# A decoder layer on one core: from the last attention weights to the results in one flat order, with the routing weights spread by DMA

## The edit

- The six late loads no longer wait for the end of the attention; the shared and router weights come in one tile `shw`, and POOL splits them during the attention (times 64) into two f16 parts.
- Everything from unit 57 of the attention's weights on is one written order for each engine. The norm is done for batches 0 to 5 together, then 6, then 7. The features are f16 parts `fth` and `ftl` besides `ftb`, and the logits and the shared expert are three f16 products in place of one f32 product.
- The routing weights are one bfloat16 table of 8 x 1024. It is copied to PSUM and back, written to device memory, and 18 transfers spread its rows over the partitions into `wide` (11 tiles of 128 x 1024 bfloat16, 2.75 MB), counted in three groups of up to four tiles. The spreading matmuls go.
- The second multiplication of a tile is POOL's (`weigh_hidden`), from `wide`. `hu` has ten buffers, in the space of `et`. PE does gate and up up to five tiles ahead of the down products; the two groups of tokens have accumulators of their own.

```diff
+        wide = fb("wide", [P, WT, B * T], BF16)
...
-        ft = fb("ft", [P, CH, B * T], F32)
+        fth = fb("fth", [P, CH, B * T], F16)
+        ftl = fb("ftl", [P, CH, B * T], F16)
...
+        shw = fb("shw", [P, CH, 2 * NI + NE], F32)
+        shh = fb("shh", [P, CH, 2 * NI + NE], F16)
+        shl = fb("shl", [P, CH, 2 * NI + NE], F16)
...
+        combs = fb("combs", [P, B, NE], BF16)
+        combt = fb("combt", [NE, B * T], BF16)
...
+        hs = et[0:NIH, 0].rearrange("p r a n -> p (r a n)").rearrange("p (g i n) -> p g i n", g=G, i=2)
+        hu = et[:, 1:4].rearrange("p g r a n -> p (g r a n)")[:, 0:HR * TOK].rearrange("p (k n) -> p k n", k=HR)
...
+        comb_mem = nc.dram_tensor("comb_mem", (NE, B * T), BF16).ap()
+        spread_in = [sem("spread_in%d" % w) for w in range(3)]
...
-            sp.wait_ge(xdone, B)
-            for dst, name in ((sgt, "shared_gate_t"), (sut, "shared_up_t"), (rwt, "router_t")):
-                sp.dma_start(dst[:], d[name].rearrange("(c p) n -> p c n", p=P)).then_inc(ffn_loaded, 16)
+            sp.wait_ge(v_ready, 2 * B)
+            for hh in range(2):
+                sp.wait_ge(k_stack[hh], B)
+            for c0, c1, name in ((0, NI, "shared_gate_t"), (NI, 2 * NI, "shared_up_t"), (2 * NI, 2 * NI + NE, "router_t")):
+                sp.dma_start(shw[:, :, c0:c1], d[name].rearrange("(c p) n -> p c n", p=P)).then_inc(ffn_loaded, 16)
             sp.dma_start(sdt[:], d["shared_down_t"].rearrange("(c p) n -> p c n", p=NIH)).then_inc(ffn_loaded, 16)
             sp.dma_start(iota8[:], d["iota8"]).then_inc(ffn_loaded, 16)
-            sp.dma_start(spread[:], d["spread"]).then_inc(ffn_loaded, 16)
+
+            sp.wait_ge(comb_rows, 1)
+            sp.dma_start(comb_mem, combt[:]).then_inc(comb_out, 16)
+            sp.wait_ge(comb_out, 16)
+            for w in range(WT):
+                p0 = 0
+                while p0 < P:
+                    e = (w * P + p0) // NI
+                    p1 = min(P, (e + 1) * NI - w * P)
+                    sp.dma_start(wide[p0:p1, w], comb_mem[e].partition_broadcast(p1 - p0)).then_inc(spread_in[w // 4], 16)
+                    p0 = p1
...
+            def split_shared(n):
+                c = n % 2
+                pool.wait_ge(ffn_loaded, 16 * 5)
+                need(pool, shared_split, (0, 1, 3)[n // 2] + (c if n >= 2 else 0))
+                if n < 2:
+                    g.tensor_scalar(shw[:, c], shw[:, c], WSCALE, None, ALU.mult).then_inc(shared_split, 1)
+                elif n < 4:
+                    g.tensor_copy(shh[:, c], shw[:, c]).then_inc(shared_split, 1)
+                else:
+                    g.tensor_tensor(shl[:, c], shw[:, c], shh[:, c], ALU.subtract).then_inc(shared_split, 1)
 
             def weigh(b):
...
+                elif w >= 2:
+                    split_shared(w - 2)
                 split_max(2 * w - 1)
...
-            for w in range(B + 2):
+            for w in range(B):
                 batch_step(w)
 
-
-            for b in range(B):
+            def keep_norm(b):
                 pool.wait_ge(xn_done, 2 * B + b + 1)
                 g.tensor_tensor(x1[:, b], x1[:, b], xn[:, b], ALU.add).then_inc(acc_step, 1)
 
+            def weigh_hidden(n):
+                pool.wait_ge(gated, n + 1)
+                pool.wait_ge(spread_in[n % WT // 4], spread_all[n % WT // 4])
+                need(pool, down_done, n - 2 - (n - 3 >= WT - 1))
+                if n - 3 >= WT - 1:
+                    pool.wait_ge(f_psum, 2)
+                g.tensor_tensor(he[:, n % 3], wide[:, n % WT, n // WT * TOK:(n // WT + 1) * TOK], hu[:, n % HR], ALU.mult).then_inc(he_done, 1)
...
-            norm_act(act, 3, slice(0, B))
-            for b in range(B):
+            def feature_high(b):
                 act.wait_ge(ft_psum, b + 1)
-                cols = slice(b * T, (b + 1) * T)
-                s.activation(ft[:, :, cols], bank[b % 2][:, 0:H].rearrange("p (c t) -> p c t", c=CH), ACT.Copy).then_inc(ft_sb, 1)
-                act.wait_ge(ft_sb, b + 1)
-                s.activation(ftb[:, :, cols], ft[:, :, cols], ACT.Copy).then_inc(ftb_sb, 1)
...
+                s.activation(fth[:, :, b * T:(b + 1) * T], bank[2 + b % 2][:, 0:H].rearrange("p (c t) -> p c t", c=CH), ACT.Copy).then_inc(ft_act, 1)
+
+            def feature_bf16(b):
+                act.wait_ge(ft_psum, b + 1)
+                s.activation(ftb[:, :, b * T:(b + 1) * T], bank[2 + b % 2][:, 0:H].rearrange("p (c t) -> p c t", c=CH), ACT.Copy).then_inc(ft_act, 1)
...
+                s.activation(expl[:], logit[:], ACT.Exp).then_inc(lg_exp, 1)
...
+            def shared_sig(n):
                 act.wait_ge(sh_psum, n + 1)
                 need(act, sh_h, n - 1)
-                s.activation(sigf[:, n % 2], psum[0:NIH, 4 + n % 2, :], ACT.Sigmoid).then_inc(sh_sig, 1)
...
+                s.activation(sigf[:, n % 2], psum[0:NIH, 4 + (n + 1) % 2, :], ACT.Sigmoid, scale=1.0 / WSCALE).then_inc(sh_sig, 1)
...
+            def feature_low(b):
+                dve.wait_ge(ft_act, 2 * b + 2)
+                cols = slice(b * T, (b + 1) * T)
+                v.tensor_tensor(ftl[:, :, cols], bank[2 + b % 2][:, 0:H].rearrange("p (c t) -> p c t", c=CH), fth[:, :, cols], ALU.subtract).then_inc(ft_low, 1)
 
             def shared_h(n):
                 dve.wait_ge(sh_sig, n + 1)
-                v.tensor_tensor(hs[:, n // 2, n % 2], psum[0:NIH, 6 + n % 2, :], sigf[:, n % 2], ALU.mult).then_inc(sh_h, 1)
...
-            dve.wait_ge(lg_psum, 1)
-            dve.wait_ge(ffn_loaded, 96)
...
-            v.scalar_tensor_tensor(out=comb[:], in0=expl[:], scalar=CSCALE, in1=hot[:, 0], op0=ALU.mult, op1=ALU.mult).then_inc(route, 1)
...
-            v.tensor_copy(combs[:, :, 0], comb[:]).then_inc(comb_split, 1)
-            dve.wait_ge(comb_split, 1)
-            v.tensor_tensor(combs[:, :, 1], comb[:], combs[:, :, 0], ALU.subtract).then_inc(comb_split, 1)
-            shared_h(3)
...
+                v.tensor_tensor(combs[:], expl[:], hot[:, 0], ALU.mult).then_inc(comb_split, 1)
...
-                need(dve, he_done, n - 1)
-                v.tensor_tensor(hu[:, n % 2], psum[:, 6 + n % 2, :], sig[:, n % 2], ALU.mult).then_inc(gated, 1)
-
-            def weigh(n):
-                dve.wait_ge(gated, n + 1)
-                dve.wait_ge(cb_psum, n + 1)
-                need(dve, down_done, n - 2 - (n - 3 >= WT - 1))
-                if n - 3 >= WT - 1:
-                    dve.wait_ge(f_psum, 2)
-                v.tensor_tensor(he[:, n % 3], psum[:, 2 + n % 2, :], hu[:, n % 2], ALU.mult).then_inc(he_done, 1)
-
...
+                need(dve, he_done, n - HR + 1)
+                v.tensor_tensor(hu[:, n % HR], psum[:, 6 + (n + 1) % 2, :], sig[:, n % 2], ALU.mult).then_inc(gated, 1)
+
+            def add_ffn(gr, jj):
+                bs = slice(gr * NB + 2 * jj, gr * NB + 2 * jj + 2)
+                dve.wait_ge(f_psum, 2 * gr + jj + 1)
+                dve.wait_ge(acc_step, gr * NB + 2 * jj + 2)
+                v.tensor_tensor(x1[:, bs], x1[:, bs], psum[:, 2 * gr + jj, :].rearrange("p (j n) -> p j n", j=2), ALU.add).then_inc(result, 1)
...
-            for b in range(B):
+            def turn_features(b):
                 pe.wait_ge(xn_done, 2 * B + b + 1)
-                need(pe, ft_sb, b - 1)
+                if b < 2:
+                    pe.wait_ge(e_done, UNITS)
+                else:
+                    pe.wait_ge(ft_low, b - 1)
                 for c in range(CH):
-                    mm = t.transpose(bank[b % 2][:, c * P:(c + 1) * P], xn[:, b, c * P:(c + 1) * P], ident[:])
+                    mm = t.transpose(bank[2 + b % 2][:, c * P:(c + 1) * P], xn[:, b, c * P:(c + 1) * P], ident[:])
                 mm.then_inc(ft_psum, 1)
...
+            def logits(b):
+                pe.wait_ge(ft_low, b + 1)
+                pe.wait_ge(shared_split, 6)
+                o = bank[1][:, b * NE:(b + 1) * NE]
                 for c in range(CH):
-                    mm = t.matmul(bank[2][:, b * NE:(b + 1) * NE], ft[:, c, b * T:(b + 1) * T], rwt[:, c, :], start=(c == 0), stop=(c == CH - 1))
-            mm.then_inc(lg_psum, 1)
-            pe.wait_ge(ftb_sb, B)
+                    hi, lo = fth[:, c, b * T:(b + 1) * T], ftl[:, c, b * T:(b + 1) * T]
+                    t.matmul(o, hi, shh[:, c, 2 * NI:], start=(c == 0), stop=False)
+                    t.matmul(o, hi, shl[:, c, 2 * NI:], start=False, stop=False)
+                    mm = t.matmul(o, lo, shh[:, c, 2 * NI:], start=False, stop=(c == CH - 1))
+                if b == B - 1:
+                    mm.then_inc(lg_psum, 1)
...
             def shared_up(n):
                 cols = slice(n // 2 * TOK, (n // 2 + 1) * TOK)
-                rows = slice(n % 2 * NIH, (n % 2 + 1) * NIH)
-                need(pe, sh_h, n - 1)
-                for c in range(CH):
-                    t.matmul(psum[0:NIH, 4 + n % 2, :], sgt[:, c, rows], ft[:, c, cols], start=(c == 0), stop=(c == CH - 1))
-                for c in range(CH):
```

(274 more changed lines are left out.)

193 lines of the change are left out of this document (95 added, 98 removed).

## The computation

```python
x = x + delta_attention(layernorm(x))           # 8 x 128 tokens, 256 wide
x = x + cross_attention(layernorm(x), ctx)      # 16 heads of 8 over the 256 features
f = layernorm(x).reshape(1024, 256)
shared = (sigmoid(f @ shared_gate.T) * (f @ shared_up.T)) @ shared_down.T       # inner width 176
weights = softmax(f @ router_w.T)               # 8 experts
comb = weights kept for the two largest of each token, 0 elsewhere
xb = f.astype(bfloat16)                         # and the experts' weights
he = sigmoid(einsum('nh,eih->nei', xb, w_gate)) * einsum('nh,eih->nei', xb, w_up)
routed = (comb[:, :, None] * einsum('nei,ehi->neh', he, w_down)).sum(axis=1)
out = x + layernorm(x) + shared + routed
```

## The kernel as it stood

| | |
|---|---|
| time, median of 3 | 932.38 us (931.39 to 947.98) |
| the profiled execution | 929.73 us, span 927.9 us |
| busy, share of the span | PE 91%, DVE 79%, ACT 71%, POOL 64% |
| granted PE clock from 830 to 840 and 840 to 850 us | 0.50, 0.50 (POOL busy 7.61 us of the first, 0 of the second) |
| 850 to 860, 860 to 900 | 0.87, 1.00 |
| 900 to 910, 910 to 928 | 0.66, 0.99 |
| last batch's attention added to `x1` | begun at 831.15 us on POOL, 0.72 us long |
| last tile weighted (`he`) | from 921.80 us on, two tiles in 1.28 us (the `he` of the last but one and of the last) |

### Profiler output for the unedited kernel

The page is one execution under the profiler, slowest core; times in us unless marked ns, Lnnn a source line. Parts: engine busy times, 40 slices in busy tenths (PEclk is TensorE's granted clock), DMA queues, the critical chain, the costliest instruction groups (busy, mean ns, idle before and its releaser), DMA issues.

```text
span 927.9 us, 22696 instructions
## 1 busy us (share of the span) xinstructions
PE 844.4 (91%) x7808; PEld 566.2 (61%) x7808; DVE 733.4 (79%) x1220; ACT 659.0 (71%) x1036; POOL 592.0 (64%) x720
## 2 busy tenths in 40 slices
PE   3567999999999999999999999999997999958887
PEld 2235777777777777777777777777762334325443
DVE  6577899889998999889988999897668589943455
ACT  3357888888888888888888888887433467753222
POOL 6349898898988988989889898868502133232000
PEclk9979999999999999999999999999995599986999
DMA  7110000100001001000010000000005000000000
GB/s 203 57 55 26 13 25 13 36 25 12 23 13 32 23 11 34 23 11 23 11 34 23 11 23 11 1 2 1 1 1 94 1 2 1 2 18 10 1 23 24
DMA packets 30354, 22.09 MB, mean 24 GB/s; under 512 B 3031, under 2 KB 29335, under 8 KB 30172
## 3 DMA queue, kind: packets, MB, share of 16 engines
q1 hardware_dynamic: 27547, 16.89, 6.4%
q0 software_dynamic: 2752, 4.49, 2.3%
HBM read 23.01 MB, written 1.05 MB: 26 GB/s over the span
## 4 chain that ended last, share of the span: by engine, by line
PE 83%; DVE 6%; ACT 4%; issue 4%; DMA 1%; POOL 1%; SPq 1%; DVEq 0%; POOLq 0%; ACTq 0%
PE psum L1455 17%; PE psum L1518 6%; PE psum L1619 6%; PE psum L1860 4%; PE psum L1587 4%; PE psum L1598 3%; PE psum L1543 3%; PE psum L1472 3%; PE psum L1471 3%; PE psum L1473 3%; PE psum L1699 2%; PE psum L1536 2%; PE psum L1502 2%; PE psum L1546 2%; PE psum L1676 2%
## 5 line engine op out<-in xcount | busy, mean ns | idle before, releaser
L1141 DVE SCALAR_TENSOR_TENSOR y<-psum,cwh,y 128x508 f32<-128x508 f32 (+2 forms) x384 | 281.7, 740 | 18.1 <-ACT y L777 9.1
L520 POOL TENSOR_TENSOR ct<-lm,levels 128x256 f16<-128x256 f32 x224 | 150.6, 704 | 4.5 <-DVE lm L1152 4.5
L506 POOL TENSOR_TENSOR sql<-sq,sqh 128x1024 f16<-128x1024 f32 x32 | 68.4, 2138 | 78.6 <-ACT sqh L834 50.1
L777 ACT ACTIVATE y<-psum,cwh 128x512 f32<-128x512 f32 x128 | 99.3, 776 | 13.4 <-PE psum L1455 13.4
L950 ACT ACTIVATE et<-psum 128x1024 f32<-128x1024 f32 x64 | 64.6, 1025 | 30.9 <-PE psum L1843 30.8
L1304 DVE TENSOR_REDUCE mx<-psum 128x4 f32<-128x1024 f32 x64 | 75.7, 1217 | 11.9 <-PE psum L1818 11.6
L1455 PE MATMUL psum<-xth,whi 128*128 128x512 f16 x256 | 78.3, 388 | 3.1 <-DVE y L1141 1.8
L1455 PE MATMUL psum<-xtl,whi 128*128 128x512 f16 x256 | 78.0, 387 | 0.0
L1455 PE MATMUL psum<-xth,wlo 128*128 128x512 f16 x256 | 77.5, 385 | 0.0
L1471 PE MATMUL psum<-woh,vth 128*128 128x256 f16 x256 | 70.5, 276 | 2.2 <-DVE y L1141 2.2
L1472 PE MATMUL psum<-wol,vth 128*128 128x256 f16 x256 | 70.5, 275 | 0.0
(11 more groups left out here) (221 smaller groups left out, 2326.4 us busy)
## 6 DMA issues: line engine op xcount, KB each, us to landing
wraw<-in_L_attn_Wv SPq DMA_DIRECT2D x32, 128.0 KB, 2.3
wo<-in_L_attn_Wo SPq DMA_DIRECT2D x16, 256.0 KB, 2.8
wraw<-in_L_attn_Wk SPq DMA_DIRECT2D x16, 128.0 KB, 2.2
wraw<-in_L_attn_Wq SPq DMA_DIRECT2D x16, 128.0 KB, 2.2
x<-in_x SPq DMA_DIRECT2D x8, 128.0 KB, 5.1
maskrow<-in_mask_row POOLq DMA_DIRECT2D x1, 1024.0 KB, 4.6
xt<-in_ctx SPq DMA_DIRECT2D x1, 1024.0 KB, 5.3
out<-x SPq DMA_DIRECT2D x8, 128.0 KB, 1.8
```

The lines of the kernel that those rows point to most:

```text
L520: g.tensor_tensor(dst, src, pick.unsqueeze(1).to_broadcast([P, NB, T // (2 * m), m]), ALU.mult).then_inc(masked[l], 1)
L777: s.activation(y[:, n], ubank[n % 2].rearrange("p (j t) -> p j t", j=NB), ACT.Identity, scale=cwh[:, (a.c // 2) % 2, n, TAPS - 1:TAPS], bi ...
L1141: v.scalar_tensor_tensor(out=y[:, n, :, sh:], in0=u[:, :, 0:T - sh], scalar=cwh[:, (a.c // 2) % 2, n, TAPS - 1 - sh:TAPS - sh], in1=y[:, n ...
```

## On the chip

The kernel now needs 4.9% less time.

| | before | after |
|---|---|---|
| time, median | 935.52 us (931.39 to 947.98, 4 runs) | 885.83 us (883.78 to 896.49, 4 runs) |
| ratio, 95% interval | | 0.9506 (0.940 to 0.961) |
| the profiled execution | 929.73 us, span 927.9 us | 886.04 us, span 884.2 us |

The account below looks back on a forecast made before the run. Predicted 905 us, range 892 to 921: bound before by a chain to the routing rows, then a loop where PE waits for DVE; rows at 857, spread 866 to 877, last tile 897, then 5.4 us and 2 us more.

Parts of the forecast that it names:

- DVE's two multiplications per tile: Old loop: PE waits for DVE, which multiplies twice per tile, about 1.9 us per tile and 42 us for 22.
- some 30 us of POOL's work: New loop: POOL's multiplications at about 1.25 us with waits, plus three more additions, about 30 us for 22 tiles.
- PE's 1.42 us per tile: New loop: PE keeps 0.88 + 0.54 = 1.42 us per tile and loses the spread matmul.
- 31 us from 866 to 897: New loop: first third of the spread landed at about 866, last tile weighted at about 897.
- the copy of the rows at 857 us: End of the chain behind the attention: routing rows copied out at about 857 us instead of 868.9.
- 905: Whole kernel: the predicted time in us, range 892 to 921; chance of faster by over 2% 0.75.
- the term that was mis-sized: Chain up to the routing rows: late loads off it, six batches normalized early, 3-pass shared expert; rows at about 857.
- the lower PE clock: Chain up to the routing rows: part of it was priced at the lower PE clock; no separate size given.
- The added costs: Behind the rows: 2 us for the memory write, spread by 18 transfers landing from about 866 to 877, two table switches.
- POOL's multiplication: New loop: costs what POOL's 512-element operation of the same types costs, 1.163 us, about 1.25 with its waits.
- The strongest way to slower: Spread at a third of the rate: last third near 900, end near 940 us; slower by over 2% had chance 0.05.

## Afterwards

### Why the prediction was too slow

**The main cause of the outcome.** Behind the attention's last maximum the new kernel takes 37.2 us less (75.3 instead of 112.5). In the loop over the 22 expert tiles, from the first weighed tile to the last, 51.8 us became 26.8: PE has less work there, busy for 24.9 us instead of 46.0, and the written order lets it do that work almost without waits. From that maximum to the copy of the routing rows 52.5 us became 32.8, by the norm in three groups, the earlier loads, the f16 products and the order together. With the old code up to the last shared product and the new loop behind it the kernel took 910.7 us and its way behind the maximum 95.0 us, so the loop with the spread is worth 17.5 us and the stretch ahead of it 19.7. The spread of the routing weights through memory took 7.1 us back: 9.8 us between the copy's start and the first weighed tile instead of 2.7. The end took 0.4 us more. The rest of the 43.7 us between the two profiled spans lies ahead of the maximum, in the attention, which in eight traces took 109 to 115 us with the old code and 109 to 123 with the new. That part is not the change's.

**The loop: its end right, its reason half wrong.** The forecast said that DVE's two multiplications per tile, for which PE waits, made the old pace of 1.9 us, and that moving one to POOL would leave some 30 us of POOL's work and PE's 1.42 us per tile. These are PE's rows for one old tile (start us, us, what, and PE's wait before it), then the stretch of the weighed tiles before and after (us, busy us and count of PE, PEld, DVE, ACT, POOL, then the granted PE clock, DMA share, GB/s):

```profile
880.45 0.38 PE L1959 MATMUL psum<-combt,spread 16*128 16x512 f16 x1
880.76 0.61 PE L1973 MATMUL psum<-wdb,he 128*128 128x256 bf16 x4
881.21 0.59 PE L1945 MATMUL psum<-ftb,wgb 128*128 128x512 bf16 x2
881.64 0.59 PE L1945 MATMUL psum<-ftb,wub 128*128 128x512 bf16 x2
882.53 0.38 PE L1959 MATMUL psum<-combt,spread 16*128 16x512 f16 x1 [0.29 <-DVE he L1396]
...
870.60:923.10 52.50, 45.96 (x215) 23.66 (x213) 28.27 (x45) 11.95 (x20) 0.00 (x0) 0.93 0.03 11
...
851.50:879.40 27.90, 24.86 (x145) 14.77 (x148) 13.07 (x20) 9.81 (x17) 26.88 (x25) 0.94 0.27 70
```

PE was busy for 46.0 of the old 52.5 us, so it was near its own limit. Its wait for DVE was 0.29 us, in every second tile. The spreading product holds PE for 0.31 us per tile (880.45 to 880.76). The new pace is 1.30 us where PE sets it, so by estimate about half of the 0.6 us gained per tile is the spreading product gone from PE, and half the waits. No run kept the spreading product in the new order to show this. After, POOL was busy for 26.9 of the 27.9 us, as the forecast had it, and PE's last two down products waited 0.6 and 0.5 us for it.

But it isn't POOL that pays. With DVE doing both multiplications from the spread tile, weighing two tiles behind the gate, the loop took 25.8 us and the kernel 888.1 us against 885.8; with DVE weighing four tiles behind the gate, it took 66.6 us; with POOL multiplying but gate and up only one tile ahead of the down products, 45.1 us and the kernel 910.3. What must come with it is the order: how many tiles share the ring of down product, gate and up, sigmoid, gate and weighing, about 3.5 us round with DVE and 4.1 with POOL at full clock. One tile in the ring gives 3.49 us per tile, two about 2.1, and once enough are in it the work of the busiest engine is the limit. The old order let two tiles into its ring, with the spreading product in it, and a round took 3.81 us.

**Half of the loop's gain was not in the sum.** The old loop held work that is not a tile's: the step from the second weighed tile to the third was 5.5 us, that between the two groups of tokens 11.65 us (897.01 to 908.66), against the usual 1.9. That is 13.3 us of its 51.8. The first held a shared down product of 16 matmuls, 3.7 us. In the second PE waited 3.0 us for DVE to add up the first group's output, since both groups used the same accumulators, and then did the other shared down product in 5.8 us, at a clock of 0.66 from 900 to 910 us. After, the groups have accumulators of their own, one shared down product stands ahead of the rows (3.5 us on the chain to them) and the other in the wait for the spread, and no step of the loop holds them. The forecast multiplied 22 tiles by 1.9 us and left them out, and still came near, since it priced the new loop as a length of its own: 31 us from 866 to 897, measured 27.9 from the first weighing's start to the last one's end.

**The step that failed: the copy of the rows at 857 us.** It ended at 842.7, 14.3 us sooner, and that is most of the 19 us by which 905 missed. 4.5 us of it had passed before the last addition to `x1`, which began at 826.6 us and not at 831.1; that is luck, since the attention's time differs between executions without the change. The other 9.8 are the term that was mis-sized, the chain behind it, from the last addition to the copy's start: 36.8 us before, forecast at 25, measured at 15.1, and 15.0 to 15.1 in three other runs that kept that stretch. Before, 6.6 us of logits and all four parts of the shared expert's first products (849.5 to 864.9 us) stood on that chain. After, only two parts do (832.4 to 837.7): the other two, which don't need the last batches, fill PE's wait for their attention and norm. The forecast also put part of the chain at the lower PE clock, which was 0.50 from 830 to 850 us in the old trace. The clock was 1.00 from 820 to 840, in a stretch where PE was busy for 18.1 of 20 us. With all eight batches normalized after the last addition PE waited 5.0 and 3.2 us, the clock was 0.50 from 820 to 837, and from the last maximum to the copy it took about 10 us more; that run doesn't part the waits from the clock. That the idle wait alone lowers the clock is not shown: filled with dead products in the old kernel, the wait ran at full clock, and the clock fell right behind it, to 0.51 from 838 to 852 us.

**The logits had no price of their own.** The f32 logits of the kernel before took 6.6 us for 32 products at the low clock. The new ones, 48 products in f16 with 8 columns each, follow each other at 25 ns (30 of them begin between 830.12 and 830.85 us), so they cost 1.2 us, some 5 us less. The Trainium skill, "TensorE: Matmul & The Clock Gate", section "Wait — 56ns, not 53.3ns?", says that starts of very small matmuls come no closer than about 25 ns; the trace agrees, with 25.2 ns.

**The added costs were right.** Writing the rows and bringing the first third of 2.75 MB to the partitions was forecast at 9 us and took 8.8; POOL's multiplication, priced at 1.163 us from an operation of the same size though not, as the forecast had it, of the same types, took 1.164. The strongest way to slower, a spread at a third of its rate, did not come: from 850 to 855 us it moved 253 GB/s, and its traffic had ended by 858 us, less than 7 us behind the first third, where the forecast had 11. PE waited only 1.6 and 0.5 us for the first two tiles, since gates and a shared down product filled the time. One reading was off: the last old tile was weighed at 923.1 us and not at 922.5, so 4.8 us stand behind it and not 5.4, as after the change.

### What to carry to other kernels

In a loop over tiles that goes round several in-order queues, add up one round of the ring and divide it by the number of tiles that the written order lets into it: moving work to another engine helps only once that is below the busiest engine's work per tile, and there it is work taken off the busiest engine that counts. Before an old pace is multiplied by the number of tiles, look for steps that are longer than the pace, since work done once per group can be moved into a wait outside the loop. A low granted clock in the rows of the old kernel is a cost that may go with the waits around it, so price work that fills such a stretch at both levels.

### What the runs showed of the hardware that I had not expected

- The granted PE clock fell to 0.50, that is 1.2 GHz, for 15 us inside dense attention work (800 to 815 us, PE busy 14.7 of 15 us), after a wait of 0.73 us, in the changed kernel. The kernel with DVE weighing two tiles behind the gate, the same code up to there, ran at 0.50 there too. Two others of that code, DVE weighing four tiles behind and POOL with the gates one tile ahead, kept 1.00, and their way from the last maximum to the last addition was 2.0 us shorter (15.7 and 15.8 against 17.7). What makes the clock fall there is not shown.
- A multiplication of 128x512 elements took 1.164 us on POOL and 0.681 us on DVE from the same tiles, 1.7 times. The Trainium skill, "GPSIMD Engine Reference", section "Engine selection", gives about 2 for two inputs and says to keep such work on VectorE; the ratio nearly agrees. In this loop the engine made little difference: 26.8 us from the first to the last tile with POOL and 25.8 with DVE, and kernels of 885.8 and 888.1 us that are not told apart.
- Eighteen transfers of 32 to 256 KB from one small table in memory, rows of 2 KB broadcast to partitions, landed 2.8 to 5.2 us after issue, 4.1 us in the median; the stretch from 850 to 852 us moved 257 GB/s.
